# The inverse standard deviation of four layer norms, as a power on POOL

### What is the reference?

```python
def _layernorm(x, axis=-1, eps=1e-05):
    m = jnp.mean(x, axis=axis, keepdims=True)
    v = jnp.var(x, axis=axis, keepdims=True)
    return (x - m) / jnp.sqrt(v + eps)
...
    x = _layernorm(x + _L0_attn_ref(x, ...), axis=-1)   # attention across heads
    x = _layernorm(x + _L0_ffn_ref(x, ...), axis=-1)    # 2 of 8 experts for each token
    x = _layernorm(x + _L1_attn_ref(x, ...), axis=-1)   # attention, 16 heads
    x = _layernorm(x + _L1_ffn_ref(x, ...), axis=-1)    # gated MLP on FP4 values
    return x
```

### What does the change do?

In `norm_phase`, so four times in a run, DVE no longer sets a tile with epsilon, and ACT no longer takes the square root. DVE adds epsilon to the variance as before, and POOL then raises it to the power of -0.5 (`rstd` = `var` ** `half`, with a 128x64 tile `half` that POOL has filled with -0.5 at the head of the phase). DVE's reciprocal is dropped. DVE waits for POOL and goes on with the same Newton step. In n3 ACT has nothing left to do.

```diff
@@ -505,10 +505,10 @@
         var = al.sb(f"{name}_var", [P, NT])
         tmp = al.sb(f"{name}_tmp", [P, NT])
         rstd = al.sb(f"{name}_rstd", [P, NT])
-        eps = al.sb(f"{name}_eps", [P, 1])
+        half = al.sb(f"{name}_half", [P, NT])
         xT = [al.ps(f"{name}_xT{i}", [P, S]) for i in range(4)]
-        (stats, link_v, std_done, normed, turned, hi_done, lo_done, stored) = al.sems(
-            name, "stats link std normed turned hi lo stored")
+        (stats, link_v, half_set, root_done, normed, turned, hi_done, lo_done, stored) = al.sems(
+            name, "stats link half root normed turned hi lo stored")
         block = ctx.enter_context(nc.Block())
 
         @block.vector
@@ -520,7 +520,6 @@
                 ins.then_inc(link_v, 1)
                 dve.wait_ge(link_v, n[0])
 
-            link(dve.memset(eps[:, :], LN_EPS))
             with dve.Fori(0, NT // STEPS) as g:
                 for i in range(STEPS):
                     t = g * STEPS + i
@@ -534,9 +533,8 @@
             link(dve.scalar_tensor_tensor(tmp[:, :], tmp[:, :], 0.25, tmp[:, :], ALU.mult, ALU.mult))
             link(dve.tensor_tensor(var[:, :], ve, vo, ALU.add))
             link(dve.scalar_tensor_tensor(var[:, :], var[:, :], 1.0 / D, tmp[:, :], ALU.mult, ALU.add))
-            dve.wait_ge(std_done, 1)
             link(dve.tensor_scalar(var[:, :], var[:, :], LN_EPS, None, ALU.add))
-            link(dve.reciprocal(rstd[:, :], tmp[:, :]))
+            dve.wait_ge(root_done, 1)
 
             link(dve.tensor_tensor(var[:, :], var[:, :], rstd[:, :], ALU.mult))
             link(dve.scalar_tensor_tensor(var[:, :], var[:, :], -0.5, rstd[:, :], ALU.mult, ALU.mult))
@@ -565,10 +563,15 @@
                     split_lo(g - 1, (g - 1) % 4)
                 split_lo(NG - 1, (NG - 1) % 4)
 
+        @block.gpsimd
+        def _(pool):
+            pool.memset(half[:, :], -0.5).then_inc(half_set, 1)
+            pool.wait_ge(link_v, 7)
+            pool.wait_ge(half_set, 1)
+            pool.tensor_tensor(rstd[:, :], var[:, :], half[:, :], ALU.pow).then_inc(root_done, 1)
+
         @block.scalar
         def _(act):
-            act.wait_ge(link_v, 7)
-            act.activation(tmp[:, :], var[:, :], ACT.Sqrt, bias=eps[:, 0:1]).then_inc(std_done, 1)
             if not final:
                 for g in range(NG):
                     act.wait_ge(turned, g + 1)
```

### What did one profiled run look like?

The page is one execution under the profiler, slowest core; times in us unless marked ns, Lnnn a source line. Parts: engine busy times, 40 slices in busy tenths (PEclk is TensorE's granted clock), DMA queues, the critical chain, the costliest instruction groups (busy, mean ns, idle before and its releaser), DMA issues. The chain is left out here.

```text
span 3595.7 us, 64481 instructions
## 1 busy us (share of the span) xinstructions
PE 2728.2 (76%) x19101; PEld 1526.9 (42%) x19102; DVE 2328.1 (65%) x5530; ACT 1755.8 (49%) x4046; POOL 1817.4 (51%) x1519
## 2 busy tenths in 40 slices
PE   2999640089970029999999999999999999926563
PEld 1333230078860014555555555555555555514442
DVE  5899971033332467777777777777777777776776
ACT  1444320056650056666666666666666666613231
POOL 0011106744447507677676777767677676503331
PEclk8999755599995559999999999999999999957786
DMA  3000041111112102222222222222122222100001
GB/s 106 1 0 0 1 170 49 50 54 56 55 51 53 36 30 57 55 62 54 59 58 55 62 54 62 56 57 60 55 62 54 60 57 56 49 9 1 0 0 47
DMA packets 146981, 172.06 MB, mean 48 GB/s; under 512 B 37616, under 2 KB 84656, under 8 KB 145456
## 3 DMA queue, kind: packets, MB, share of 16 engines
q1 hardware_dynamic: 118960, 142.83, 14.1%
q0 software_dynamic: 8192, 16.79, 1.6%
q10 hardware_dynamic: 19584, 9.44, 0.9%
HBM read 69.85 MB, written 31.98 MB: 28 GB/s over the span
## 5 line engine op out<-in xcount | busy, mean ns | idle before, releaser
L1343 DVE CUSTOM_DVE_ANT_0 a_score<-a_score,a_bias 128x512 f32<-128x512 f32 x1024 | 690.2, 716 | 411.0 <-PE a_score L1227 410.8
L1306 ACT ACTIVATE a_prob<-a_score,a_neg_max 128x512 f32<-128x512 f32 x1024 | 691.7, 685 | 10.3 <-DVE a_neg_max L1343 9.6
L1314 ACT ACTIVATE a_pT<-a_turned 128x512 f32<-128x512 f32 x512 | 305.7, 597 | 563.1 <-PE a_turned L1237 563.1
L1237 PE MATMUL a_turned<-ident,a_prob 128*128 128x128 f32 x4096 | 560.9, 280 | 0.5 <-ACT a_prob L1306 0.5
L1249 PE MATMUL a_mixed<-a_pT,a_v 128*64 128x512 f32 x2048 | 551.7, 617 | 1.0 <-DVE a_attT L1375 1.0
L1237 PEld LDWEIGHTS a_turned<-ident,a_prob 128*128 128x128 f32 x4096 | 439.3, 141 | 218.9 <-issue 212.9
L1472 POOL TENSOR_TENSOR a_qk_lo<-a_qk,a_qk_hi 128x512 f16<-128x512 f32 x256 | 296.4, 1158 | 433.1 <-DVE a_qk_hi L1359 433.1
L1463 POOL TENSOR_TENSOR a_qk<-a_qk,a_cc 128x512 f32<-128x512 f32 x256 | 326.2, 1274 | 129.6 <-DMA a_qk_sw<-a_qk 127.8
L1353 DVE COPY a_pT<-a_turned 128x512 f32<-128x512 f32 x512 | 351.6, 687 | 1.8 <-PE a_turned L1237 1.8
L1466 POOL TENSOR_TENSOR a_qk<-a_qk,a_qk_sw 128x512 f32<-128x512 f32 x256 | 325.6, 1272 | 20.1
L1464 POOL TENSOR_TENSOR a_qk_sw<-a_qk_sw,a_ss 128x512 f32<-128x512 f32 x256 | 326.8, 1277 | 0.0
(11 more groups left out here) (286 smaller groups left out, 6062.9 us busy)
## 6 DMA issues: line engine op xcount, KB each, us to landing
a_qk_sw<-a_qk SPq DMA_DIRECT2D x1024, 64.0 KB, 2.0
a_rden_bc<-a_rden_rows SPq DMA_DIRECT2D x256, 128.0 KB, 2.9
moe_rows<-moe_zero SPq DMA_DIRECT2D x9, 1024.0 KB, 12.0
moe_in<-moe_rows SPq DMA_DIRECT2D x72, 128.0 KB, 2.1
moe_results<-moe_res ACTq DMA_DIRECT2D x72, 128.0 KB, 2.0
a_rden_rows<-a_rden_T SPq DMA_DIRECT2D x512, 1.0 KB
ld_stage<-in_xT_dram SPq DMA_DIRECT2D x16, 256.0 KB, 3.1
out_dram<-x_tok SPq DMA_DIRECT2D x16, 256.0 KB, 2.3
```

The source lines that it names most:

```text
L1237: mm = pe.transpose(turned[h][:, c, :], prob[:, p % 2, h, c * P:(c + 1) * P], ident[:, :])
L1306: act.activation(prob[:, p % 2, h, :], score[p % 2][h][:, :], ACT.Exp, bias=neg_max[:, p, h:h + 1], scale=-1.0, accum_out=sums[:, g % 2, h ...
L1314: act.activation(pT[:, g % 2, 0, :, p * P:(p + 1) * P], turned[0][:, :, :], ACT.Copy).then_inc(pT0_done, 1)
L1343: dve.tensor_tensor_reduce(out=score[p % 2][h][:, :], in0=score[p % 2][h][:, :], in1=bias[:, 2 * g + h, j:j + S], scale=-UNSCALE, scalar=B ...
```

### How long did it take before?

| | |
|---|---|
| median of 3 runs | 3594.5 us |
| profiled execution | 3597.4 us, span 3595.7 us |
| PE busy | 2728.2 us (76%) |
| DVE busy | 2328.1 us (65%) |
| POOL busy | 1817.4 us (51%) |
| ACT busy | 1755.8 us (49%) |

### What was predicted before the run?

One dependent chain bounds each norm: 1.27 + 0.4 - 0.20 - 0.15 = 1.3 us gained less the power's 2 us, four times, about 3 us lost on 3594.5 us. Forecast 3596 us, range 3588 to 3622 us.

### Did it help?

Change in run time: +0.95%.

| | before | after |
|---|---|---|
| median of the runs timed together | 3594.63 us | 3627.91 us (3625.67 to 3630.35) |
| span of the profiled execution | 3595.7 us | 3625.6 us |
| POOL busy | 1817.4 us | 1862.2 us |
| DVE busy | 2328.1 us | 2319.4 us |

The kernel is slower: the ratio is 1.0095, 95% interval 1.0078 to 1.0113. The medians are 33.3 us apart, the two traces 29.9 us.

A forecast was written before the change was run, and what follows sets the result against it.

The forecast's parts named there:

- power's own time: POOL's power over 64 columns in each norm: shown by no row, put at eight times a plain operation, 2 us.
- What bounds the norm: Between a norm's statistics and scaling: one dependent chain of 128x64 operations bounds; every further microsecond of power costs four.
- The likeliest case: In the four norms: a power of 2 us each loses about 3 us; within 0.2% of before, chance 0.58.
- The other side: In the norms: POOL powers element by element, about 10 us for 64 columns, kernel about 3629 us; slower chance 0.36.
- The small terms: Per norm: semaphore waits both ways 0.15 us, plain arithmetic on 64 columns 0.25 us, DVE's part before the statistics 0.4 us shorter.
- two handovers: Semaphores from DVE to POOL and back around the power: about 0.15 us together in a norm.
- 64 plain columns: Plain POOL arithmetic on a norm's 64 columns: some 0.25 us; at that time the four norms would gain about 4 us.
- head of the norm: Before a norm's first statistics: without the epsilon memset, DVE's part there shrinks by about 0.4 us.

### Why was the prediction wrong?

**The main cause.** POOL needs 10.57 us to raise a 128x64 tile to the power -0.5, about 160 ns for each column, and DVE waits for it in each of the four norms with nothing else to do. From the epsilon add to the Newton step a norm takes 10.96 us, where root, epsilon add and reciprocal took 1.27 us: 4 x 9.69 = 38.8 us more. With the power replaced by a multiplication on the same engine, with the same waits, the kernel took 3587.93 us; with that multiplication and the power running behind it, unread by DVE, 3587.77 us; with the change as it is, 3627.91 us. DVE's wait for POOL fell from 43.0 us in four norms to 2.0 us with the multiplication, 41 us less, which accounts for the 40 us between these kernels. So they are the power's own time, all of it waited for.

**What bounds the norm: right.** The prediction said that between statistics and scaling every engine waits for a few dependent operations, that nothing overlaps the power, and that each microsecond of it costs four. With all four powers still running but unread, the kernel took 3587.77 us instead of 3627.91 us.

**The power's own time: this step failed.** The likeliest case took it as eight times a plain POOL operation, 2 us, and so put the whole change within 0.2%. No row supported the factor of eight. A multiplication in the same place takes 0.32 us, the power 10.57 us, a factor of 33. Against the column alone the gap is wider: a plain POOL tensor_tensor takes 1274 ns at 512 columns and 320 ns at 64, so (1274 - 320) / 448 = 2.1 ns for a column, and the power takes 160 ns.

The Trainium skill, "GPSIMD Engine Reference", section "Elementwise — side-by-side cycle accounting", gives about 2.6 cycles an element for a two-input operation at 1.2 GHz, which is 2.2 ns as an estimate; the 2.1 ns above agree.

**The other side: right.** The sentence on the strongest way to a slower kernel, a power of about 10 us and 3629 us in all, came out, at 10.57 us and 3627.91 us. That the total fits to 1.1 us is partly luck. It put the loss of the four norms at 34.7 us (4 x (10 - 1.32)); in the traces they lost 38.2 us, and some microseconds were won outside them (below). It was treated as the lesser case and the range was closed at 3622 us. With a term that no row bounds and that is multiplied by four, the range had to reach past that case.

**The small terms: nearly right.** The two handovers, by semaphore from DVE to POOL and back, were put at 0.15 us; the gaps in the timeline of n0 are 453.78 - 453.69 = 0.09 us and 464.46 - 464.35 = 0.11 us. The 64 plain columns were put at 0.25 us and took 0.32 us. The head of the norm was to become 0.4 us shorter without the epsilon memset, and that was too much. In n1, DVE before the change stood idle for 0.54 us, set epsilon in 0.06 us and stood idle for 0.34 us more. Without the memset it stands idle for 0.80 us, so 0.14 us is saved. These are DVE's lines at the head of n1, of the kernel before and then of the changed kernel:

```profile
1231.18 0.06 DVE L523 MEMSET n_eps<- 128x1 f32 x1 [0.54 <-PEq L1000]
1231.58 1.24 DVE L527 BATCH_NORM_STATS2 n_st<-x_tok  x5 [0.34 <-DVE n_eps L523]
```

```profile
1234.55 1.47 DVE L526 BATCH_NORM_STATS2 n_st<-x_tok  x6 [0.80 <-PEq L1003]
```

**What stays open.** The chains (38.8 us longer) and the heads of the norms (0.14 us shorter each) make a loss of 38.8 - 4 x 0.14 = 38.2 us. The medians differ by 33.3 us, with an interval from 28 to 41 us (0.0078 and 0.0113 of 3594.63), so 38.2 us lies inside it. With the multiplication in place of the power, chains and heads make a gain of 2.8 us (4 x 0.57 + 4 x 0.14; the chain took 0.70 us instead of 1.27 us) where 6.5 us was measured, and the interval begins at 4 us (0.0011 of 3594.39). Some microseconds were therefore won outside the chains. The traces show where. From the end of one norm's scaling to the next norm's first statistics (for n0 from the start), the trace of before spends 3406.0 us in all; the four traces with POOL in the norm (the change, the multiplication, the power beside it, the power in two parts) spend 3397.2 to 3399.1 us. Each of the four stretches is shorter in all of them, so the longer pause in the norms slowed nothing behind it. It is so even ahead of n0, where nothing was changed: the first statistics begin at 437.84 us in the trace of before and at 434.9 to 435.8 us in the others. About 3 us of the difference belong to the one execution of the kernel before that was traced: it took 3597.4 us, against medians of 3594.4 to 3594.6 us. Beyond that and the heads some 3 to 5 us are left, whose cause no run shows; they are about a tenth of the effect and of the other sign.

### What carries over to other kernels?

An operation that no row of the trace has is not priced by a multiple of a plain one: its range must be as wide as the ignorance, times its count, or it is left to a first measurement. A power on POOL belongs where nobody waits for it, and in a short dependent chain ACT's function and DVE's reciprocal are far shorter (0.35 and 0.55 us against 10.57 us for 128x64). A test that keeps the operation and takes its consumer away shows at once whether its time or its place is the cost.

### What did the hardware show beside that?

- POOL's power of a float32 tile (the exponent was -0.5 in every power that was run) goes by columns, 160 ns each and about 0.36 us fixed (128x16 in 2.9 us, 128x48 in 8.0 us), with no first-use cost that the traces show.
- While POOL raised a 128x64 tile to a power for 10.6 us, DVE's scaling of 128x128 tiles ran at its usual 341 ns.
- The change removed two more of ACT's table loads than the four of the square roots: the one ahead of the exponential in the expert phase and the one ahead of the sine in attention 1 are gone from the trace as well. Neither had bounded anything. The first ended at 521.7 us, for an exponential that began at 530.7 us; behind the second ACT waited 13.2 us for DVE.
